# A language-model tower on one core: extra identity products on TensorE in the setup and in the first iteration

## The edit

A helper `keep_busy(o, n)` multiplies the identity with itself n times into a PSUM bank whose contents are never read. It is called in the setup, 10 times ahead of the wait for the centring matrix and 16 times ahead of the first transposes of embeddings, and in iteration 0 in the places where later iterations have feed-forward products: 5 for each of the six `hidden` calls and 9 for the first `second_layer`. The wait for the identity (`s_first`) moves to the start. Each bank is taken with `take`, as `hidden` does.

```diff
+            def keep_busy(o, n):
+
+                for _ in range(n):
+                    mm(o[:, 0:P], ident[:, :], ident[:, :], start=True, stop=True)
...
                 if has_back:
                     hidden(b, 0)
                     hidden(b, 1)
+                else:
+                    keep_busy(take(pe, i, "hidden_ready", 0), 5)
+                    keep_busy(take(pe, i, "hidden_ready", 1), 5)
                 project(i, 2, 0)
...
                 if has_back:
                     hidden(b, 2)
+                else:
+                    keep_busy(take(pe, i, "hidden_ready", 2), 5)
                 project(i, 2, 1)
...
                     hidden(b, 3)
                     hidden(b, 4)
+                else:
+                    keep_busy(take(pe, i, "hidden_ready", 3), 5)
+                    keep_busy(take(pe, i, "hidden_ready", 4), 5)
                 project(i, 2, 2)
                 key_values(i, 2)
                 outputs(i, 1)
                 project(i, 2, 3)
                 if has_back:
                     hidden(b, 5)
+                else:
+                    keep_busy(take(pe, i, "hidden_ready", 5), 5)
                 if has_next:
                     turn_norm(i + 1)
                 if has_back:
                     second_layer(b, 0)
+                else:
+                    keep_busy(bank_of("hidden_ready", 5), 9)
                 turn_states(i, 2)
...
+            pe.wait_ge(s_first, N_FIRST)
+            keep_busy(bank[SPARE[0]], 10)
             pe.wait_ge(s_center, N_CENTER)
...
-            pe.wait_ge(s_first, N_FIRST)
+            keep_busy(bank[SPARE[0]], 16)
             turn_embeddings(0)
```

## The program it belongs to

```python
h = einsum('bsr,dr->bsd', embed_table[x], proj_up)          # (32, 512, 192)
n = layernorm(h)
Q, K = xpos(n @ Wq, +1), xpos(n @ Wk, -1)                    # 6 heads of 128
V = n @ Wv                                                   # 6 heads of 64
scores = einsum('bihd,bjhd->bhij', Q, K) * 128**-0.5 * decay_mask
out = group_norm_per_head(einsum('bhij,bjhv->bihv', scores, V))
h = h + (out * silu(n @ Wg)) @ Wo
n = layernorm(h)
# class tokens 0..5 of each sequence: gated choice between two routes of two-layer networks
# all other tokens:
h = h + gelu(n @ fc1_w.T + fc1_b) @ fc2_w.T + fc2_b
```

## Where the time went without the edit

| | |
|---|---|
| time, median of 3 (lowest to highest) | 1646.18 us (1646.05 to 1648.35) |
| the profiled execution's own time | 1646.06 us |
| its span in the trace | 1644.2 us |
| TensorE busy over the span | 97% |
| TensorE busy in 0 to 100 us, at each 20 us | 12.66, 17.46, 14.75, 14.18, 16.50 us |
| granted clock of TensorE in 72:76, 76:80, 80:84, 84:88, 88:92, 92:96 us | 0.79, 0.50, 0.85, 1.00, 0.50, 0.65 |
| granted clock in 40:44, 44:48, 48:52 us | 0.95, 0.62, 1.00 |
| DMA busy share of the core's 16 engines, 8:36 us and 36:40 us | 0.98 to 1.20, then 0.38 |

### Its profile

The page is one execution under the profiler, slowest core; times in us unless marked ns, Lnnn a source line. Parts: engine busy times, 40 slices in busy tenths (PEclk is TensorE's granted clock), DMA queues, the critical chain, the costliest instruction groups (busy, mean ns, idle before and its releaser), DMA issues.

```text
span 1644.2 us, 38367 instructions
## 1 busy us (share of the span) xinstructions
PE 1587.5 (97%) x12548; PEld 1436.5 (87%) x12548; DVE 1326.6 (81%) x3105; ACT 900.5 (55%) x1682; POOL 753.5 (46%) x678
## 2 busy tenths in 40 slices
PE   6799999999999999999999999999999999999988
PEld 3689998898999889999988999998989998899977
DVE  3788888888888888888888888888888888888852
ACT  3455555655555565555555655555665554655533
POOL 1545444545544544544454454445445444445410
PEclk9899999999999999999999999999999999999989
DMA  8000000000000000000000000000000000000042
GB/s 227 4 5 13 13 11 12 8 8 13 13 13 10 10 11 8 13 13 13 10 8 13 8 13 13 13 10 8 13 8 13 13 10 7 13 8 13 10 151 64
DMA packets 45093, 34.40 MB, mean 21 GB/s; under 512 B 10321, under 2 KB 40977, under 8 KB 44881
## 3 DMA queue, kind: packets, MB, share of 16 engines
q1 hardware_dynamic: 40976, 29.94, 6.6%
q0 software_dynamic: 4096, 4.20, 1.4%
HBM read 21.24 MB, written 12.88 MB: 21 GB/s over the span
## 4 chain that ended last, share of the span: by engine, by line
PE 48%; issue 25%; POOL 21%; DVE 4%; POOLq 1%; DMA 1%; ACT 0%; DVEq 0%; ACTq 0%
PE ring L983 9%; POOL kr L548 9%; PE resid L995 8%; POOL emb L521 6%; PE ring L985 5%; POOL q_t L548 5%; PE ring L931 4%; PE ring L912 3%; PE ring L900 2%; PE ring L943 2%; PE ring L947 1%; PE ring L867 1%; DVE rot_s L1237 1%; PE ring L921 1%; PE ring L863 1%
## 5 line engine op out<-in xcount | busy, mean ns | idle before, releaser
L548 POOL TENSOR_TENSOR q_t<-rot_c,rot_s 128x512 f32<-128x512 f32 x192 | 268.7, 1399 | 241.2 <-DVE rot_s L1242 241.2
L548 POOL TENSOR_TENSOR kr<-rot_c,rot_s 128x512 f32<-128x512 f32 x192 | 242.8, 1279 | 62.2 <-DVE rot_s L1237 61.5
L995 PE MATMUL resid<-fc,hid 128*128 128x192 f32 x1536 | 271.2, 329 | 0.0
L995 PEld LDWEIGHTS resid<-fc,hid 128*128 128x128 f32 x1536 | 247.1, 190 | 5.5 <-issue 5.3
L931 PE MATMUL ring<-q_t,k_t 128*128 128x128 f32 x1536 | 202.7, 279 | 0.1
L931 PEld LDWEIGHTS ring<-q_t,k_t 128*128 128x128 f32 x1536 | 189.7, 192 | 4.6 <-ACT k_t L652 0.3
L983 PE MATMUL ring<-x_t,fc_hi 128*128 128x512 f32 x576 | 174.1, 411 | 1.4 <-DVE x_t L1332 1.4
L652 ACT ACTIVATE k_t<-ring 128x512 f32<-128x512 f32 x192 | 104.5, 595 | 117.4 <-PE ring L900 117.3
L1242 DVE TENSOR_TENSOR rot_s<-rot_s,sin_q 128x512 f32<-128x512 f32 x192 | 165.8, 863 | 0.0
L712 ACT ACTIVATE hid<-ring,fc_b 128x512 f32<-128x512 f32 x192 | 132.1, 688 | 61.1 <-PE ring L985 60.3
L535 POOL TENSOR_TENSOR gn_rstd<-gn_ve,neg_half 128x1 f32<-128x1 f32 x96 | 53.2, 554 | 239.5 <-DVE gn_ve L1295 239.5
(11 more groups left out here) (155 smaller groups left out, 3486.1 us busy)
## 6 DMA issues: line engine op xcount, KB each, us to landing
out<-res SPq DMA_DIRECT2D x32, 192.0 KB, 2.0
out<-res SPq DMA_DIRECT2D x32, 96.0 KB
out<-res SPq DMA_DIRECT2D x32, 91.5 KB
emb<-in_table,ids POOLq DMA_INDIRECT x128, 2.4
sin_q<-in_sin_t SPq DMA_DIRECT2D x6, 256.0 KB, 7.2
sin_k<-in_sin_t SPq DMA_DIRECT2D x3, 512.0 KB, 6.8
sin_k<-in_ain_t SPq DMA_DIRECT2D x4, 384.0 KB, 5.0
sin_q<-in_ain_t SPq DMA_DIRECT2D x4, 384.0 KB, 6.8
```

What stands on the lines that cost most here:

```text
L548: nc.gpsimd.tensor_tensor(o, rot_c[:, n % 3, :], rot_s[:, n % 3, :], ALU.add).then_inc(s_rot, 1)
L995: last = mm(hb[t // 2][:, (t % 2) * D:(t % 2 + 1) * D], hid[:, m, t * P:(t + 1) * P], fc2[:, m, :], start=False, stop=m == NF - 1, skip_gr ...
```

## A guess before measuring

The prediction took TensorE, often at 1.2 GHz, to be on the chain in the first 100 us, whose end carries into the total. Gains of 3 us (setup) and 2 us (iteration 0) sum to 5 us: 1641.0 us, range 1637.0 to 1645.0.

## Timing with the edit

The edit hardly moved the run time (-0.47%).

The change makes the kernel faster: 1639.26 us median of 20 executions against 1646.53 us, a ratio of 0.9953 (95% interval 0.9945 to 0.9961), which is 7.3 us. The profiled execution took 1639.23 us, with a span of 1637.4 us.

What follows compares the result with a forecast made beforehand.

Steps and rivals of the forecast that it cites:

- The two parts: Setup and iteration 0: net gains of 3 us and 2 us from the fillers, 5 us in sum.
- The net gain of about 3 us: Setup: embeddings' transposes lose 1 to 2 us, but the roughly 11 us at half speed that follow shrink; 3 us net.
- ScalarE's table copies end the setup: Setup: about 11 us of ScalarE work, ending at 36.57 us before, bounds the setup once TensorE's half-speed stretch shrinks.
- the clock was to be up from about 12 us on: Setup: if the clock rises by about 12 us, the sixteen fillers end near 16 to 17.5 us.
- delay late projections by 0.4 us: Iteration 0: fillers mostly fill waits for VectorE and delay late projections by about 0.4 us.
- give 2.5 us back around 79 us: Iteration 0: clock kept up around 79 us, products return about 2.5 us before VectorE limits again; net 2 us.
- the sum: First 100 us: setup 3 us plus iteration 0 2 us, a forecast gain of 5 us.
- the output projections behind the unfilled wait of 3.5 us: End of iteration 0: the 3.51 us idle before 88.48 us gets no filler, so the slow output projections stay.
- the loop was to be untouched and at full speed: Steady loop: holds TensorE at full speed and is not changed; the gain of the first 100 us carries into the total.
- The other way that was named: Setup: 26 fillers at half speed (11 us) push embeddings near 20 us, iteration 0 gains nothing: 1649 us; slower given 0.05.

## Review

### Why the prediction was right

**The main cause is TensorE's clock.** In 0 to 100 us the kernel's chain runs through TensorE, and TensorE often ran at 1.2 GHz, when its work began and behind waits. The fillers occupy it there, and the same useful products then take less time: a pair of setup products 0.65 us instead of 1.29 us, four score products 1.05 us instead of 1.71 us, with a granted clock of 1.00 in 76 to 80 us where it was 0.50. The Trainium skill states on its page "TensorE: Matmul & The Clock Gate", part 1, that the default is the throttled state and that activity releases it; the two levels that it gives, 1.2 and 2.4 GHz, are those that the rows show as 0.50 and 1.00. Eight kernels were profiled, one execution each. In the five with the sixteen fillers of the setup, the first projection starts at 31.33 to 34.01 us, and in the three without them at 36.67 to 39.29 us. In the five with the fillers of iteration 0, the clock stays at 1.00 from 56 to 80 us, and the stretch from the first projection of sequence 1 to the last group-norm product of the iteration takes 10.63 or 10.64 us. In the three without them the clock falls to 0.50 between 72 and 82 us, and the stretch takes 12.07, 13.23 and 13.27 us. A further test was a set of 13 fillers added behind the wait ahead of iteration 0: it took 5.28 us itself, and the unchanged products behind it, which now ran after the clock's rise, took 4.09 us instead of 6.47 us.

**The two parts were predicted as 3 + 2 us and measured as 3.8 + 3.1 us.** With the setup's fillers alone the kernel took 1642.80 us, with those of iteration 0 alone 1643.52 us, against 1646.64 us. Together that is 6.9 us, and the whole change gained 7.3 us: the parts add up, within 95% intervals of 3.0 to 6.4 us for the first and 1.5 to 5.1 us for the second. The prediction of 1641.0 us was 1.7 us too high, within its range.

**Setup.** The net gain of about 3 us, with the embeddings' transposes 1 to 2 us later, was right in the profiled execution: 1.92 us later, and the first projection 3.37 us earlier. That ScalarE's table copies end the setup was right as well: they end 3.37 us earlier, and the first projection starts 0.10 us after them before and after. The ten fillers delayed the centring products by 1.31 us (7.71 to 9.02 us); with these at a higher clock, the delay was gone at the last product ahead of the sixteen (11.66 us in both). One step did not hold: the clock was to be up from about 12 us on. It rose near 9 us, during or behind the ten fillers, fell again at about 12.8 us, 0.8 us into the sixteen, and came back at about 16.2 us:

```profile
12.00:12.50 0.50, 0.50 (x5) 1.00 0.99 207
12.50:13.00 0.50, 0.50 (x7) 0.80 0.98 197
13.00:13.50 0.50, 0.50 (x4) 0.50 0.97 184
...
16.00:16.50 0.50, 0.50 (x5) 0.78 1.20 291
16.50:17.00 0.50, 0.50 (x7) 1.00 1.22 292
```

(TensorE after the change, in stretches of half a microsecond: length, busy, records, clock, DMA share, GB/s.) So the sixteen ran at half speed between these two points and ended at 17.4 us, at the late end of what was expected. With the ten alone the kernel gained nothing (ratio 1.0, 0.9988 to 1.0011); there the clock fell again in a 3.46 us wait for the embeddings.

**Iteration 0.** The fillers were to delay late projections by 0.4 us and then give 2.5 us back around 79 us. They took 0.5 us of the lead (1.97 to 1.46 us from 56 to 74 us) and gave 2.60 us back (1.46 to 4.06 us). The same 2.6 us show with the iteration's fillers alone: 10.63 us from the first projection of sequence 1 to the last group-norm product, against 13.23 us before.

**What the sum missed.** First, the output projections behind the unfilled wait of 3.5 us were to stay slow. They did start at half speed, but the clock came back 3.5 us after the wait's end instead of 6.3 us, which gave 1.29 us. This is chance as far as the traces show: from the last group-norm product to the loop's first product it took 6.98 us with the change and 8.27 us before, but 6.87, 7.98, 8.35 and 8.37 us in the four other profiled kernels with the fillers of iteration 0. VectorE's weight split, which the loop's first product waits for, leaves no more than 1.5 us to gain there. Second, the unfilled wait ahead of iteration 0 was not in the sum: at half speed the products behind it took 1.49 us of the setup's lead. From the first product behind that wait to the first score products it took 7.27 us, against 5.78 us before; but with the fillers of iteration 0 alone it took 7.02 us too, so this loss is not tied to the setup's fillers. Third, the loop was to be untouched and at full speed, and yet 1.4 us of the 6.8 us between the two profiled spans come from one loop iteration near 1340 to 1360 us, where both executions wait 3.4 us for GpSimd but only the one before the change lost its clock behind it. That the change brings this about was not shown; in each of the other six profiles the iteration took 52.58 us or more. So of the 6.8 us between the two spans, 4.06 us stand at the last group-norm product of iteration 0, and the 2.7 us behind it are not shown to be the fillers' work. In this pair the terms that the sum left out (a loss of 1.49 us, gains of 1.29 and 1.4 us) partly cancel, and that its 5 us came as near as it did is in part luck.

**The other way that was named**, all 26 fillers at half speed and no early rise, with 1649 us, did not happen. The ten did run mostly at half speed, but the clock rose among the sixteen or ahead of them in all four profiled kernels that had both, and also in the one that had the sixteen without the ten.

### What to carry to other kernels

A filler pays where the engine would wait anyway, or where it delays less than it gives back (the sixteen delayed the transposes by 1.92 us here, and the setup still ended 3.37 us earlier), and only if what follows is limited by that engine. Count what the clock gives back up to the point where another engine sets the pace again. Put it inside the wait: behind it, 13 fillers cost 5.28 us at half speed and got 2.4 us back (1643.36 us); moved into the wait, the same 13 left the kernel at 1638.52 us, not clearly different from the 1639.26 us without them. And read such a gain from medians and from stretches rather than from one pair of spans, since the point at which the clock rises moves between executions by several microseconds (from about 27 to about 32 us in the setup without fillers).

### What was not expected of the hardware

- The clock's history differs between executions: the mean granted clock of the changed kernel was 0.986 to 0.994 over its 20 executions. The same setup products, without fillers, went to full speed at about 27 us in the profile before and at about 32 us in that of the kernel with the fillers of iteration 0 alone, which moved the first projection from 36.67 to 39.29 us. The Trainium skill warns of this on its page "TensorE: Matmul & The Clock Gate", part 1 ("it's run-variable"), for the number of products that run cold; the two traces agree.
- In the unchanged setup TensorE worked without a gap from 15.40 us and came to full speed only at about 27 us; behind the wait ahead of iteration 0, before the change, it was back about 2.9 us after the first product.
- The clock also fell without a long wait: at about 12.8 us after the change, with gaps of 0.57 us at most since 4.59 us, and at 33.7 us in the kernel with 13 more fillers inside the wait ahead of iteration 0, in the second of two waits of 1.14 and 1.01 us.
- Until the first recorded fall, the clock column reads 1.00 even where the products take twice their time (1.29 us a pair at 16 us before the change). There the durations decide.
